# Explicit orders for every engine and load over attention and MoE, a router in pieces, and an expert down product of rounded parts and rests

**Trace summary.** How to read it: one execution, slowest core, us unless ns; L and a number is a source line. 1 busy time by engine, 2 the same in 40 slices (tenths; PEclk the granted TensorE clock), 3 DMA queues, 4 the chain that set the end, 5 groups by cost and what they waited for, 6 DMA issues and landing times.

```text
span 351.1 us, 6608 instructions
## 1 busy us (share of the span) xinstructions
PE 326.3 (93%) x2364; PEld 279.0 (79%) x2364; DVE 236.0 (67%) x569; ACT 189.5 (54%) x492; POOL 104.6 (30%) x229
## 2 busy tenths in 40 slices
PE   4848899999999999799989998999899999999996
PEld 3537698989989998677778877787678889999994
DVE  1686869965857794877756776658755566666562
ACT  2476786343225242767675567557655345666630
POOL 1233411010021602675556366445533501000000
PEclk9967999999999999999999999999999999999999
DMA  6999970000001100352000000000000000000000
GB/s 167 309 249 314 264 264 6 2 1 2 3 0 43 35 0 2 85 125 67 1 2 1 2 0 3 2 0 3 1 2 0 2 0 2 15 18 16 26 21 30
DMA packets 14959, 18.27 MB, mean 52 GB/s; under 512 B 5837, under 2 KB 11406, under 8 KB 14799
## 3 DMA queue, kind: packets, MB, share of 16 engines
q1 hardware_dynamic: 14926, 17.85, 18.4%
HBM read 16.80 MB, written 1.05 MB: 51 GB/s over the span
## 4 chain that ended last, share of the span: by engine, by line
PE 68%; DVE 9%; ACT 8%; POOL 5%; DMA 4%; SPq 3%; issue 3%; ACTq 0%; POOLq 0%; DVEq 0%
PE bank L1065 23%; PE bank L1380 8%; PE bank L1351 7%; PE bank L1338 6%; PE bank L1208 6%; PE bank L1432 6%; PE bank L1370 5%; POOL P L408 4%; DMA wq<-in_wq 4%; ACT P L653 3%; PE bank L1420 2%; PE bank L1082 1%; DVE negmax L986 1%; SPq L256 1%; PE bank L1135 1%
## 5 line engine op out<-in xcount | busy, mean ns | idle before, releaser
L408 POOL TENSOR_SCALAR P<-P,rowrcp 128x256 f32<-128x256 f32 x128 | 59.1, 480 | 74.7 <-DVE rowrcp L981 74.7
L653 ACT ACTIVATE P<-bank,negmax 128x256 f32<-128x256 f32 x128 | 58.9, 473 | 38.2 <-DVE negmax L986 38.2
L986 DVE TENSOR_REDUCE negmax<-bank 128x4 f32<-128x1024 f32 x32 | 39.1, 1221 | 12.3 <-PE bank L1338 11.8
L1351 PE MATMUL bank<-ident,P 128*128 128x128 f32 x256 | 34.5, 278 | 6.9 <-POOL P L408 6.5
L1351 PEld LDWEIGHTS bank<-ident,P 128*128 128x128 f32 x256 | 28.1, 140 | 14.8 <-POOL P L408 13.8
L1065 PE MATMUL bank<-XH,WH 128*128 128x256 f32 x128 | 38.1, 297 | 0.3 <-ACT hb L505 0.3
L1065 PE MATMUL bank<-XL,WH 128*128 128x256 f32 x128 | 36.2, 283 | 0.0
L1065 PE MATMUL bank<-XH,WL 128*128 128x256 f32 x128 | 36.2, 282 | 0.0
L1370 PE MATMUL bank<-PT,KVN 128*64 128x256 f32 x256 | 31.2, 385 | 0.7 <-DVE PT L976 0.7
L976 DVE COPY PT<-bank 128x512 f32<-128x512 f32 x32 | 21.9, 686 | 12.0 <-PE bank L1351 11.4
L1208 PE MATMUL bank<-wd,hb 128*128 128x256 f32 x128 | 29.1, 381 | 0.3 <-DVE X L788 0.3
(11 more groups left out here) (138 smaller groups left out, 758.0 us busy)
## 6 DMA issues: line engine op xcount, KB each, us to landing
stage<-in_wgu SPq DMA_DIRECT2D x4, 512.0 KB, 9.0
wq<-in_wq SPq DMA_DIRECT2D x4, 512.0 KB, 14.5
woT<-in_woT SPq DMA_DIRECT2D x4, 512.0 KB, 11.8
kcqT<-in_kcqT SPq DMA_DIRECT2D x4, 384.0 KB, 10.5
stageM<-in_gup SPq DMA_DIRECT2D x16, 96.0 KB, 2.5
X<-in_x SPq DMA_DIRECT2D x4, 256.0 KB, 5.8
wd<-in_wd SPq DMA_DIRECT2D x1, 1024.0 KB, 20.7
out_x<-X SPq DMA_DIRECT2D x8, 128.0 KB, 1.7
```

Source lines behind the costliest of these rows:

```text
L408: last = pool.tensor_scalar(Pb[u % 2][:, h, :], Pb[u % 2][:, h, :], rowrcp[:, u % 4, h:h + 1], 1.0, ALU.mult, ALU.mult)
L653: last = act.activation(Pb[u % 2][:, h, :], bank[:, 2 * (u % 2) + h // 2, (h % 2) * S:(h % 2 + 1) * S], ACT.Exp, bias=negmax[:, u % 4, h:h ...
L986: dve.tensor_reduce(negmax[:, u % 4, :], bank[:, 2 * (u % 2):2 * (u % 2) + 2, :].rearrange("p a (h s) -> p (a h) s", h=2), AX.X, ALU.max, ...
L1351: last = pe.transpose(bank[:, 4 + lt, h * P:(h + 1) * P], Pb[u % 2][:, h, lt * P:(lt + 1) * P], ident[:, :])
```

**Starting point.**

| what | value |
| --- | --- |
| time, median of 3 runs | 353.54 us (351.58 to 353.66) |
| the profiled execution's own time | 352.93 us |
| its span in the profile | 351.1 us |
| TensorE (PE) busy | 326.3 us, 93% of the span |
| VectorE (DVE) busy | 236.0 us, 67% |
| ScalarE (ACT) busy | 189.5 us, 54% |
| GpSimd (POOL) busy | 104.6 us, 30% |
| HBM read | 16.80 MB |
| mean granted TensorE clock | 0.985 |

**Computes.**

```python
# x: (4, 256, 256), ctx: (4, 256, 64); each layer works on layernorm(x) and adds to x
kv = ctx @ W_k.T + b_k                                   # layer 0, attention
sim = (xn @ kv) @ kv.T / 16
x += softmax(layernorm(sim) * gamma + beta)
h = silu(xn @ w_gate) * (xn @ w_up)                      # layer 0, FFN, 1024 wide
x += keep_2_of_4(h) @ w_down
q_big = einsum('bshk,hkq->bshq', xn @ Wq.T, w_kc_q)      # layer 1, attention, 16 heads
scores = einsum('bhsr,bhlr->bhsl', q_big @ W_qr, rope(ctx) @ W_kr)
x += einsum(softmax(scores) @ rope(ctx), w_kc_kv) @ Wo.T
probs = softmax(xn @ gate_weight.T)                      # layer 1, MoE, 1024 tokens, 32 experts
val = top8(probs) / sum(top8(probs))                     # 8 groups, each with its dominant expert
act = silu(xn @ gate[g]) * (xn @ up[g])                  # 96 wide per group
x += sum_g w[t, g] * (act[g] @ down[g])
```

**Change tried.**

- Every engine's order from the start to the end is now a list of calls, and the lists of layer 0 are in a new order. In attention, the units are no longer in step: two scores may stand one behind the other, and folds, queries, context and output products stand at other places.
- The loads are in a new order, the first input ahead of the keys' inputs. A fold chunk's load is split, so that G waits for `qr` and `kcqT` alone, T for `krB`, M for `wq`, and N for `kckv` and `woT`.
- The router is in three pieces (`router_max`, `router_exp`, `router`), with `moe_silu` by itself; the negated maximum has two buffers.
- The expert down product was six float32 matmuls per tile. Now the down weights are split once (`dn_high`, `dn_low`), the transposed activations once per tile (`at_high`, `at_low`), and 18 F32R matmuls give the product. The next use of the activations' banks waits for `at_low`.

```diff
--- before.py
+++ after.py
...
         r1 = overlay([("wq", [P, NH, D], F32), ("kcqT", [P, 2, NH, HK], F32)],
-                     [("QH0", [P, NP, S], F32R), ("QH1", [P, NP, S], F32R), ("QL0", [P, NP, S], F32R), ("QL1", [P, NP, S], F32R)])
+                     [("QH0", [P, NP, S], F32R), ("QH1", [P, NP, S], F32R), ("QL0", [P, NP, S], F32R), ("QL1", [P, NP, S], F32R)],
+                     [("dnH", [P, 6, D], F32R), ("r1a", [P, 512], F32), ("aTL0", [P, 6, P], F32R), ("aTL1", [P, 6, P], F32R),
+                      ("r1b", [P, 512], F32), ("dnL", [P, 6, D], F32R)])
...
+            def gain_load():
+                sp.dma_start(gamma[:, :], ins["gamma"].partition_broadcast(P)).then_inc(ld_gb, 16)
+                sp.dma_start(beta[:, :], ins["beta"].partition_broadcast(P)).then_inc(ld_gb, 16)
+
+            def qr_load(c):
+                sp.dma_start(qr[0:96, :, 4 * c:4 * c + 4], ins["qr"][:, :, 4 * c:4 * c + 4]).then_inc(ld_fold[c], 16)
+
+            def kcq_load(c):
+                sp.dma_start(kcqT[0:96, :, 4 * c:4 * c + 4], ins["kcqT"][:, :, 4 * c:4 * c + 4]).then_inc(ld_fold[c], 16)
+
+            def kr_load(c):
+                sp.dma_start(krB[:, 2 * c:2 * c + 2], ins["krB"][:, 2 * c:2 * c + 2]).then_inc(ld_kr[c], 16)
+
+            def wq_load(c):
+                sp.dma_start(wq[:, 4 * c:4 * c + 4], ins["wq"][:, 4 * c:4 * c + 4]).then_inc(ld_wq[c], 16)
+
+            def wo_load(c):
+                if c >= 2:
+                    sp.wait_ge(fN, 2 * c - 2)
+                sp.dma_start(kckv[:, 4 * c:4 * c + 4], ins["kckv"][:, 4 * c:4 * c + 4]).then_inc(ld_wo[c], 16)
+                sp.dma_start(woT[:, c % 2], ins["woT"][:, 4 * c:4 * c + 4]).then_inc(ld_wo[c], 16)
+
+            def wd_load():
+                sp.dma_start(wd[:], ins["wd"]).then_inc(ld_wd, 16)
+
+            def rope_key_load():
+                for tile, name in ((kT[:], "kT"), (kTrot[:], "kTrot"), (KVN[:], "kN")):
+                    sp.dma_start(tile, ins[name]).then_inc(ld_key, 16)
+
+            def index_load():
+                sp.dma_start(dom[:, :], ins["dom"]).then_inc(ld_idx, 16)
+                sp.dma_start(mg[:, :], ins["mg"].partition_broadcast(P)).then_inc(ld_idx, 16)
+
             x_load(0)
+            key_load()
             x_load(1)
-            sp.dma_start(gamma[:, :], ins["gamma"].partition_broadcast(P)).then_inc(ld_gb, 16)
-            sp.dma_start(beta[:, :], ins["beta"].partition_broadcast(P)).then_inc(ld_gb, 16)
+            ident_load()
             w_load(0)
+            gain_load()
             x_load(2)
+            qr_load(0)
+            kcq_load(0)
+            x_load(3)
+            wo_load(0)
             w_load(1)
-            x_load(3)
+            qr_load(1)
+            kcq_load(1)
+            wq_load(0)
+            index_load()
+            wo_load(1)
+            kr_load(0)
             w_load(2)
             w_load(3)
-
-            def fold_load(c):
-                hs = slice(4 * c, 4 * c + 4)
-                sp.dma_start(qr[0:96, :, hs], ins["qr"][:, :, hs]).then_inc(ld_fold[c], 16)
-                sp.dma_start(kcqT[0:96, :, hs], ins["kcqT"][:, :, hs]).then_inc(ld_fold[c], 16)
-                sp.dma_start(krB[:, 2 * c:2 * c + 2], ins["krB"][:, 2 * c:2 * c + 2]).then_inc(ld_fold[c], 16)
-                sp.dma_start(kckv[:, hs], ins["kckv"][:, hs]).then_inc(ld_fold[c], 16)
-                sp.dma_start(wq[:, hs], ins["wq"][:, hs]).then_inc(ld_fold[c], 16)
-
-            def wo_load(c):
-                sp.dma_start(woT[:, c % 2], ins["woT"][:, 4 * c:4 * c + 4]).then_inc(ld_wo[c], 16)
-
-            fold_load(0)
-            wo_load(0)
-            fold_load(1)
-            wo_load(1)
-            sp.dma_start(wd[:], ins["wd"]).then_inc(ld_wd, 16)
-            fold_load(2)
-            sp.wait_ge(fN, 2)
+            qr_load(2)
+            kr_load(1)
+            wq_load(1)
+            qr_load(3)
+            kcq_load(2)
+            kr_load(2)
+            kcq_load(3)
+            wq_load(2)
+            wq_load(3)
+            wd_load()
+            rope_key_load()
+            kr_load(3)
             wo_load(2)
-            fold_load(3)
-            sp.wait_ge(fN, 4)
             wo_load(3)
...
+            def dn_high():
+                act.wait_ge(ld_dn, 16 * N_DN)
+                act.wait_ge(sc_ready, 24)
+                act.activation(dnH[:, :, :], dnT[:, :, :], ACT.Copy).then_inc(dn_hi, 1)
+
+            def router_exp(t):
                 act.wait_ge(r_max, t + 1)
-                act.activation(prob[:, t % 2, :], bank[:, 2 * (t % 2), 0:NE], ACT.Exp, bias=rneg[:, 0:1]).then_inc(r_exp, 1)
+                act.activation(prob[:, t % 2, :], bank[:, 2 * (t % 2), 0:NE], ACT.Exp, bias=rneg[:, t % 2:t % 2 + 1]).then_inc(r_exp, 1)
+
+            def moe_silu(t):
+                act.wait_ge(r_max, t + 1)
                 if t == 0:
                     act.wait_ge(m_lo, 4)
                 if t >= 2:
...
                                           ACT.Silu)
                 last.then_inc(m_silu, 1)
...
+            exponential(30)
+            exponential(31)
+            pt_high(29)
+            moe_silu(0)
+            pt_high(30)
+            router_exp(0)
+            pt_high(31)
+            router_exp(1)
+            moe_silu(1)
+            at_high(0)
+            router_exp(2)
+            at_high(1)
+            moe_silu(2)
+            ln_high(14)
+            router_exp(3)
+            at_high(2)
...
-            def router(t):
-
+            def router_max(t):
+
+                if t >= 2:
+                    dve.wait_ge(r_exp, t - 1)
                 logits = bank[:, 2 * (t % 2), 0:NE]
                 dve.wait_ge(g_ready, t + 1)
                 mark(dve.max(mx8[:, :], logits))
                 sync()
-                dve.tensor_scalar(rneg[:, :], mx8[:, 0:1], -1.0, None, ALU.mult).then_inc(r_max, 1)
+                dve.tensor_scalar(rneg[:, t % 2:t % 2 + 1], mx8[:, 0:1], -1.0, None, ALU.mult).then_inc(r_max, 1)
+
+            def router(t):
+
                 dve.wait_ge(r_exp, t + 1)
                 pr_ = prob[:, t % 2, :]
...
+            def dn_low():
+                dve.wait_ge(dn_hi, 1)
+                dve.wait_ge(sc_ready, 24)
+                dve.tensor_tensor(dnL[:, :, :], dnT[:, :, :], f32(dnH[:, :, :]), ALU.subtract).then_inc(dn_lo, 1)
+
+            def at_low(t):
+
+                dve.wait_ge(at_out, t + 1)
+                if t >= 2:
+                    dve.wait_ge(dn_ready, t - 1)
+                dve.tensor_tensor(aTL[t % 2][:].rearrange("p (a c) s -> p a (c s)", a=2),
+                                  bank[:, 2 * (t % 2):2 * (t % 2) + 2, 0:384],
+                                  f32(actT[t % 2][:]).rearrange("p (a c) s -> p a (c s)", a=2), ALU.subtract).then_inc(at_lo, 1)
...
+            pt_low(31)
+            router(0)
+            context_out(15)
+            weighted(0)
+            router_max(1)
+            router(1)
+            weighted(1)
+            at_low(0)
+            ln_finish(14)
+            add_o(3, 0)
+            add_o(3, 1)
             ln_start(15)
-            for t in range(8):
-                if t:
-                    weighted(t)
-                if t in (2, 4):
-                    ln_low(13 + t // 2)
-                if t == 3:
-                    ln_finish(15)
-                if 1 <= t < 7:
-                    router(t + 1)
-                if t >= 1:
-                    finish(t - 1)
+            router_max(2)
+            at_low(1)
+            router(2)
+            weighted(2)
+            ln_low(14)
+            finish(0)
...
                         if i % 2 == 0:
-                            pe.wait_ge(ld_fold[i // 2], 16 * 5)
+                            pe.wait_ge(ld_fold[i // 2], 16 * 2)
...
                         pe.wait_ge(fG_out, i + 1)
+                        if i % 2 == 0:
+                            pe.wait_ge(ld_kr[i // 2], 16)
...
+                        if i % 2 == 0:
+                            pe.wait_ge(ld_wq[i // 2], 16)
...
-                    pe.wait_ge(at_out, t - 1)
+                    pe.wait_ge(at_lo, t - 1)
...
             def moe_down(t):
                 pe.wait_ge(at_out, t + 1)
                 if t == 0:
-                    pe.wait_ge(ld_dn, 16 * N_DN)
+                    pe.wait_ge(dn_lo, 1)
                     pe.wait_ge(o_out, 2 * NB - 1)
                 else:
                     pe.wait_ge(x_out, t)
                 for c in range(6):
-                    last = pe.matmul(bank[:, 6, 0:D], actT[t % 2][:, c, :], dnT[:, c, :], start=(c == 0), stop=(c == 5))
+                    for w in (dnH, dnL):
+                        pe.matmul(bank[:, 6, 0:D], actT[t % 2][:, c, :], w[:, c, :], start=(c == 0 and w is dnH), stop=False)
+                pe.wait_ge(at_lo, t + 1)
+                for c in range(6):
+                    last = pe.matmul(bank[:, 6, 0:D], aTL[t % 2][:, c, :], dnH[:, c, :], start=False, stop=(c == 5))
                 last.then_inc(dn_ready, 1)
...
```

(494 more changed lines are left out.)

770 lines of the change are left out of this document (343 added, 427 removed).

**Forecast.** The prediction took TensorE to bound the kernel. Gains of 5 us (start), 2 us (attention) and 1.1 us (down product) made 8.1 us, less 1.6 us for new waits: 353.5 - 6.5 = 347.0 us, range 341.5 to 353.5 us.

**After the run.** The kernel now needs 4.4% less time.

| | before | after |
| --- | --- | --- |
| time, median of four runs | 353.6 us (351.58 to 355.77) | 338.19 us (337.97 to 338.52) |
| ratio, 95% interval | | 0.9558 (0.952 to 0.9597) |
| span of the profiled execution | 351.1 us | 336.7 us |
| PE busy | 326.3 us, 93% | 320.5 us, 95% |
| VectorE busy | 236.0 us | 241.9 us |

The change saves 15.4 us, 4.4%. The prediction had 6.5 us, and 338.19 us lies under its range.

A forecast was written before the change was run, and what follows sets the result against it.

The forecast's parts named there:

- new waits: Whole kernel: 1.6 us given back for waits where durations on the chip don't fit the fixed lists.
- The step on attention: Attention, TensorE idle 4.3 us from 140 to 180 us: scores that run ahead and lists win back 2 us.
- The step on the start: Start, 10 to 40 us: earlier folds fill TensorE's idle time, 4 us, and the clock gives 1 us: 5 us.
- The step on the down product: MoE: 18 F32R matmuls take 2.45 us a tile against 2.59 us in float32; eight tiles give 1.1 us.
- The way to a slower kernel: Attention: rigid lists put row maxima or exponentials behind late VectorE work, costing 9.6 us: 357 us; slower by over 1%: 0.12.

**Why the prediction was wrong.**

The direction was right, the size was not: 6.5 us were predicted and 15.4 us came (353.6 to 338.19 us). The sum was 5 us for the start, 2 for attention and 1.1 for the down product, less 1.6 for new waits, and all of these were off: the traces show 0, 10.8 and 3.6 us, together 14.4 us, and no new wait of TensorE's behind the start that comes near 1.6 us. The start was taken too high and the rest too low, so the total was off by less than its parts.

**The main cause of the gain is attention.** In the kernel before, TensorE stood still ahead of the transposes of the scaled probabilities. Counted from the start times of its matmuls against what they take back to back, it lost 9.7 us there over the attention stage, in 12 of 32 units for over 0.12 us at a time. A unit's chain runs scores, row maximum (1.22 us), exponential (1.93 us), reciprocal, scaling on GpSimd (1.84 us), transposes, and the loop of equal steps gave TensorE too little else to do between one unit's scores and its transposes. The new lists leave 1.5 us of it, the plain changes from one block of matmuls to the next, so 8.2 us of the stage's 10.8 are these stalls. That this chain was on the path before and is off it after was shown by leaving half of GpSimd's scaling out: the kernel before fell to 347.33 us (beside 355.01, ratio 0.9765), while the changed kernel took 337.74 in place of 338.19 us, and its trace shows TensorE no faster through attention. One unit before, where the waiting is seen on both sides (timeline: start, us, engine, idle before and who ended it):

```profile
175.48 1.84 POOL L408 TENSOR_SCALAR P<-P,rowrcp 128x256 f32<-128x256 f32 x4 [1.63 <-DVE rowrcp L981]
...
177.38 1.09 PE L1351 MATMUL bank<-ident,P 128*128 128x128 f32 x8 [0.97 <-POOL P L408]
```

**What does it is an order fitted across engines, not one move.** The changed lists compute scores one more unit ahead. With that alone in the old loop (scores ahead of transposes on TensorE, row maximum ahead of the copy on VectorE) the kernel took 361.84 us, 2% more than before: ScalarE's wait for the maximum fell from 33.9 to 2.6 us, but context products now waited 8.3 us for VectorE's addition of the output product into a tile, which holds the bank that they need. With VectorE's step put in the order that this lead wants, and the layer norm's transposes directly behind the probabilities', it took 349.22 us (ratio 0.982). The reciprocal ahead of the copy and the layer norm's transposes moved in the same way, without the lead, gave 356.24 us beside 355.01, slightly slower. With the lead taken out of the changed lists, all else left in place, they took 376.77 us, worse than the old loop (a part of that being a lower clock in attention). What of the rest, about 4.3 us between the fitted loop's 10.3 us of lost time and the lists' 6.0, belongs to which call of the lists was not tried.

**The step on attention: 2 us predicted, 10.8 measured.** The prediction had the right place and the right wait, and read it too small. It took TensorE's idle time (4.3 us in the first 40 us, 6.5 us of waits on scaled P in all) as the whole, and then less than half of it. A matmul's modelled end hides a part of each wait: ahead of the transposes at 177.38 us the profile shows 0.97 us idle, while the matmul before them had started 1.35 us earlier and takes 0.21 us back to back, so 1.14 us were lost. The weight loads had waited 13.8 us for the same scaled tiles; counted by start times TensorE lost 9.7 us there. The row that showed the kind of stage was ScalarE's, 38.2 us idle ahead of the exponentials, for a row maximum nearly every time:

```profile
L653 ACT ACTIVATE P<-bank,negmax 128x256 f32<-128x256 f32 x128 | 58.9, 473 | 38.2 <-DVE negmax L986 38.2
```

From 140 to 290 us ScalarE waited for it in 27 of 32 units and GpSimd for a reciprocal in 31. With both waiting nearly every step, the time from a unit's scores to its transposes set the pace in part, and the new lists hid nearly all of what TensorE had lost by it. The other 2.6 us of the 10.8 lie in many small places; the largest is 0.9 us ahead of the context product behind the last transposes.

**The step on the start: 5 us predicted, nothing measured.** The prediction said that folds whose data come earlier would fill TensorE's idle time from 10 to 40 us. With the new loads, load waits and lists of layer 0 alone the kernel took 354.35 beside 354.54 us (ratio 1.0001, 0.9972 to 1.003). The folds did come earlier (the first one's matmuls started at 16.5 us, before at 25.3), yet at 60 us and at 140 us TensorE had lost the same time in both kernels (24.8 us at 140 us in either). The clock gave nothing back either: from 20 to 40 us the granted clock was 0.66 after and 0.74 before, where 1 us had been counted on a better one.

That lower clock hides little. In the two other traces with all the new lists of the start (half of the scaling left out, and the lead taken out) the clock there was 0.76, and TensorE had lost 1.3 and 1.0 us less at 140 us than before. So the start is worth some 1 us at best.

What ends the waits there is not the fold's data but the chain of the first layer's attention. From the chain that ended last in the kernel after (start, us, what):

```profile
17.78 0.47 POOL var_eps L402
...
19.96 0.69 POOL rstd L393
...
21.83 0.59 ACT XN L511
22.46 1.13 PE bank L1460 x4
```

GpSimd first serves the first similarity's normalisation and then the layer norm that TensorE waits for; the wait for its normalised input XN (4.3 us) and one for the low part XL (2.2 us) took the place of the 4.6 us for outS. That a fold fills a gap saves time only if TensorE is full later because of it; here FFN's start hung on the same chain. This last reading is argued from the trace, not tried by itself.

**The step on the down product: 1.1 us predicted, 3.6 us in the trace.** The arithmetic was right in kind: 18 F32R matmuls against 12 records of float32. The rate was not. It was taken from a piece of twelve matmuls of 1.63 us that began with a change of block; 12 and 6 take 1.43 and 0.72 us here, so 0.119 us each in place of 0.136, and a tile's product fell from 2.59 to 2.15 us: 8 x 0.44 = 3.5 us. The count of the whole trace has 3.6 us less work. With this part alone the kernel took 352.13 beside 354.54 us, ratio 0.9929 (0.99 to 0.9957), so 1.5 to 3.5 us; there a stall of 0.6 us where the weights are split took part of it back, and the changed lists have no such stall. The Trainium skill, "FP8 and Floating Point Precision", section TensorE Precision Notes, says that true FP32 takes four passes through the array. An estimate by that page is three passes for four, 0.75 of the time. Measured is 2.15 / 2.59 = 0.83, since an F32R matmul took 0.119 us and a quarter of a float32 one 2 x 0.216 / 4 = 0.108 us. The subtractions hid, as said: VectorE was busy 5.9 us longer in all, and TensorE did not wait for them.

**The way to a slower kernel** (an order that doesn't fit the chip's durations) is real, only not for this change: the lead alone in the old loop and the changed lists without their lead, two orders that fit badly, took 2% and 6% more than before.

**What to carry to other kernels.**

Where other engines wait in nearly every step of a loop, price the chain of one unit (here about 1.2 + 1.9 + 1.8 us and the steps between) against the work that the bottleneck has between its two ends. The shortfall can all come back, as it nearly did here, and it can be more than the idle time that the bottleneck's row shows. A lead of one more unit was worth nothing here until the other engines' orders were fitted to it, above all where a bank is shared: look for the new wait that each move makes. Take a rate from a long run of equal matmuls, not from a short piece that begins with a change of block.

**What was unexpected of the hardware.**

The granted clock at the start differs between runs of one and the same order of layer 0, and more of it did not mean more work done. From 20 to 40 us it was 0.74 in the kernel before, and 1.00 in the run with half of the scaling left out, whose layer 0 is the same:

```profile
20.00:40.00 20.00, 15.22 (x86) 12.35 (x87) 14.67 (x45) 13.85 (x34) 5.47 (x18) 1.00 0.97 277
```

TensorE started 86 matmuls in that stretch at the full clock and 96 with part of it at half; at 140 us it had lost 26.0 us against 24.8. So there the clock was not what held TensorE back; what did is open. Over whole runs the record is mixed. With the loads and lists of layer 0 alone, the five runs with a mean clock of 0.985 to 0.995 took 353.21 to 353.39 us, and the five with 0.976 to 0.981 took 355.31 to 356.37 us. Of sixteen runs of the kernel before in one session, the nine at 1.00 took 353.8 to 355.2 us, yet the fastest, 351.92 us, had 0.99.
